# A later and grouped spread of the combine weights, and the second half's shared chunk one item earlier, in a layer-norm, expert-mix and routed-FFN kernel

## The chip, the cores and the metric

The kernel runs on one core of a Trainium2 chip. The metric is the device time of one execution in microseconds (us), the median of three runs. Engines have short names: PE (matmul), ACT (ScalarE), DVE (VectorE), POOL (GpSimd), SP (SyncE, which issues all DMAs here). Each has its own instruction stream, and they meet only through semaphores.

## What is computed

There are 1,024 tokens with 256 features. Block 1 normalises each token and sends it through a gated unit whose weights are one of four context matrices, chosen by the token's id. Block 2 normalises again, and adds a shared expert and 16 routed experts (intermediate width 96), of which each token takes the best 4.

```python
x = x + xattn(layernorm(x), ids, ctx, ctx, ctx)
x2 = layernorm(x)
scores = sigmoid(x2 @ router_w.T)
idx = top_k(scores + e_bias, 4)
w = scores[idx] / sum(scores[idx]); combine = scatter(w)      # (tokens, 16)
for e in range(16):
    g, u = split(x2 @ gate_up[e].T)
    acc += combine[:, e] * ((silu(g) * u) @ down[e].T)
x = x + acc + (silu(x2 @ sg.T) * (x2 @ su.T)) @ sd.T
```

## The kernel before

Every operand of a matmul is split into a high and a low part (`_hi`, `_lo`), and each product is three matmuls of 128 x 512: hi*lo, hi*hi, lo*hi. The tokens are two halves of 512 (`h` 0 and 1).

Block 1 is eight mixes (`mix(0)` to `mix(7)`), four for each of two layers, each with four context matrices of six matmuls. Block 2 runs over a list of 26 items `(h, c)`: chunk `c` 0 is the shared expert with the router's rows beside it, chunks 1 to 12 are 128 rows each of the routed experts' gate and up. An item has position `g` in the list; `place[h, c]` is the position of an item. The second half's shared chunk `(1, 0)` stands among the first half's routed chunks, so that its routing can be worked out in time; `place[1, 0]` is 9, `place[1, 1]` is 14. For item `g` the steps are:

- PE: `gate_or_up` for gate (6 matmuls) and up (6 matmuls), and `down` of item `g - 2` (6 matmuls).
- ACT: `silu_gate` on the gate's bank (L517), and `hid_high` (`h_hi` from `hid`, L527).
- DVE: `product` (`prod` = act_sb times the token's combine weight, L737), `hidden_2` (`hid` = prod times up, L750), `hid_low` (`h_lo` = hid - h_hi, L755).
- `up` of item `g` waits for `hid` of item `g - 2` (the bank), `gate` for its silu.

The combine weights of a half are made thus: `router` on PE, `score` on ACT (a sigmoid between two table loads), `mark_best` and `normalise_scores` on DVE (L688 to L719, a chain of small operations, each waiting for the one ahead), `combine_transposes` on PE (L922), `combine_rows` on ACT (L491 and L492: `combt`, then `comb_row`). For the first `BY_MATMUL` = 2 routed items of half 0 the weights are spread over the partitions by a matmul (`spread_weights`, L932) into a side bank; for the others SP writes `comb_row` to DRAM and reads it back by broadcast DMAs into `x` and `ids`.

Banks 4 and 5 are side banks. `side_order` is the list of their users in PE's order, and `wait_side_read` makes a user wait until the one before it in the same bank has been read.

The expert weights come in 15 pieces through four stage slots. ACT makes a piece's high part (`high_part`, L445), POOL its low part (`low_part`, L415, two halves of 128 x 512, each reading two SBUF tensors); the last six, pieces 9 to 14, are made by ACT between the items (`late_pieces`). POOL's own order is fixed: the low parts of pieces 9 and 10, then `rstd_of(3)`, then the low parts of 11 to 14. `rstd_of(3)` belongs to the second block-2 layer norm: `x1_transposes(1, .)` on PE (L865), `copy_x1` on ACT (L500), `tile_stats(3)` and `layer_norm_vars(3)` on DVE (L602, L608, L611), `rstd` on POOL (L421), `apply_norm(3)` on ACT and `layer_norm_apply(3)` on DVE (`shift` L617, then two tiles each, L469 and L625), `norm_transposes` on PE (L849), `x_high` and `x_low` (L452, L632), and then the gate of item `(1, 0)`.

In each engine's code the order is the order in which it is written; nothing reorders it.

Of the kernel before, what the change touches and what calls it, by code (L numbers as in the profile page):

```python
# [76 lines left out]
def build(nc, x_d, xt_d, ids_d, ctx_d, bias_d, gu_d, wd0_d, wd_d, consts_d, out_d):  # L77
# [4 lines left out]
    with ExitStack() as ctx:  # L82
# [80 lines left out]
        acc_done, out_ready = sem("acc_done"), sem("out_ready")  # L163


        early = 8
        items = [(0, c) for c in range(early + 1)] + [(1, 0)]
        items += [(0, c) for c in range(early + 1, ITEMS)] + [(1, c) for c in range(1, ITEMS)]
        N = len(items)
# [2 lines left out]
        side_order = [("n1", 0, 0, 4), ("n1", 0, 1, 5), ("n1", 1, 0, 4), ("n1", 1, 1, 5),  # L172
                      ("n2", 0, 0, 4), ("n2", 0, 1, 5), ("router", 0, 0, 5)]
        for g in range(1, N):
            if g == 1:
                side_order += [("combt", 0, 0, 4)]
            if g <= BY_MATMUL:
                side_order += [("spread", *items[g], 4 + g % 2)]
            if g == BY_MATMUL:
                side_order += [("x1", 1, 0, 5), ("x1", 1, 1, 4)]  # L180
            if g == place[1, 0] - 2:
                side_order += [("n2", 1, 0, 4), ("n2", 1, 1, 5)]
            if g == place[1, 0] + 1:
                side_order += [("router", 1, 0, 5)]
            if g == place[1, 1] - 1:
                side_order += [("combt", 1, 0, 5)]
        side_at = {u[:3]: n for n, u in enumerate(side_order)}

# [252 lines left out]
        def _(act):  # L441
# [124 lines left out]
            for g in range(1, N):  # L566
                if g == place[1, 0] - 1:
                    x_high("n2", 1, 0)
                    x_high("n2", 1, 1)
                if g == place[1, 0] + 2:  # L570
                    score(1)
                if g == place[1, 0]:
                    router_logits(1)
                if g == BY_MATMUL + 1:
                    copy_x1(1)
                silu_gate(g)
                if g == 1:
                    combine_rows(0)
                if g in late_pieces:
                    high_part(late_pieces[g])  # L580
                if g == place[1, 1] - 1:
                    combine_rows(1)
                hid_high(g)
                if g == 5:
                    apply_norm(3)

        @block.vector
        def _(dve):
# [216 lines left out]
            x_low("n2", 0, 1)  # L805
            pick(7, masked[1], [1])
            hidden_2(0)
            marks = mark_best(0)
            normalise_scores(0, marks)
            hid_low(0)  # L810
            pick(7, masked[1], [2, 3])
            add_block_1(7)
            for g in range(1, N):
                if g == place[1, 0] - 1:
                    x_low("n2", 1, 0)
                    x_low("n2", 1, 1)
                product(g)
                if g == place[1, 0] + 2:
                    marks = mark_best(1)
                hidden_2(g)  # L820
                if g == place[1, 1] + 1:
                    output(0)
                hid_low(g)
                if g == 3:
                    for t in range(TT):
                        tile_stats(3, t)
                    layer_norm_vars(3)
                if g == 5:
                    layer_norm_apply(3)
                if g == place[1, 0] + 2:  # L830
                    normalise_scores(1, marks)
# [3 lines left out]
        def _(pe):  # L835
# [173 lines left out]
                    1: lambda: (gate_or_up(0, False), gate_or_up(0, True), router(0))})  # L1009
            for g in range(1, N):  # L1010
                gate_or_up(g, False)
                if g == 1:
                    combine_transposes(0)
                gate_or_up(g, True)
                if g <= BY_MATMUL:
                    spread_weights(g)
                if g == place[1, 0] - 2:
                    norm_transposes("n2", 3, 1)
                if g == place[1, 0] + 1:
                    router(1)  # L1020
                if g == place[1, 1] - 1:
                    combine_transposes(1)

                if g >= LAG and downs_at[g - LAG]:
                    for n in downs_at[g - LAG]:
                        down(n)
                if g == BY_MATMUL:
                    x1_transposes(1, 0)
                    x1_transposes(1, 1)

# [46 lines left out]
```

## Time and profile before

| | us |
|---|---|
| median of 3 runs | 177.33 (177.27 to 177.39) |
| the profiled execution, its own time | 177.39 |
| its span, first to last instruction | 175.5 |
| PE busy | 170.0 (97%) |
| DVE busy | 111.8 (64%) |
| ACT busy | 68.8 (39%) |
| POOL busy | 39.2 (22%) |

The profile lists for each engine its busy time, then the chain of work that ended last, and for each group of instructions the busy time, the mean duration and the idle time ahead of it. A timeline row gives start, duration, engine, line, operation and tiles, and in brackets the idle time before it with what ended it. PE's rows overlap, since a matmul's end is modelled: its pace is read from the starts, and a matmul of 128 x 512 follows the one before after 0.23 us. The granted clock of PE is full throughout (2.4 GHz).

### The profile page before, as it was taken

Reading aid. Unit: us, or ns where it says so; the run is one execution under the profiler, and the core shown is the slowest. Engines: PE = TensorE matmul, PEld = TensorE weight load, DVE = VectorE, ACT = ScalarE, POOL = GpSimd, SP = SyncE. Lnnn points to the kernel's source line nnn. Section 1 sums busy time; section 2 is a strip of 40 time slices with the busy share of each in tenths; the row PEclk is TensorE's granted clock in tenths of the full one; section 3 lists DMA queues with packets and bytes.
Section 4 is the critical chain, followed back from the end, with each engine's and each line's share of the span. In section 5 each row is a group of like instructions: output and inputs, shape, how many; then the busy total and the mean of one; then the engine's idle time right before and its main releaser. Section 6 shows DMA issues by size and latency. Waiting matters only on the chain.

```text
span 175.5 us, 2246 instructions
## 1 busy us (share of the span) xinstructions
PE 170.0 (97%) x754; PEld 133.1 (76%) x754; DVE 111.8 (64%) x228; ACT 68.8 (39%) x109; POOL 39.2 (22%) x38
## 2 busy tenths in 40 slices
PE   7989999999999999999999999999999999999992
PEld 2468888888887888888887778888888888888871
DVE  0678897795586687687778453764854554444452
ACT  2463433333125865824554546251422222223320
POOL 3593020684120008249293000000000000000000
PEclk9999999999999999999999999999999999999999
DMA  4999004074400004942112100004271221200003
GB/s 148 271 417 329 8 0 121 0 220 138 120 0 4 0 9 149 273 123 72 46 60 60 60 0 4 0 7 160 83 256 59 83 71 64 63 8 0 0 2 120
DMA packets 7451, 15.83 MB, mean 90 GB/s; under 512 B 1296, under 2 KB 1904, under 8 KB 7312
## 3 DMA queue, kind: packets, MB, share of 16 engines
q1 hardware_dynamic: 7440, 15.69, 27.9%
q8 instruction: 6, 0.10, 0.2%
q14 instruction: 5, 0.04, 0.1%
HBM read 14.57 MB, written 1.11 MB: 89 GB/s over the span
## 4 chain that ended last, share of the span: by engine, by line
PE 93%; DMA 3%; SPq 1%; ACT 1%; issue 0%; DVE 0%; DVEq 0%
PE bank L887 26%; PE bank L970 14%; PE bank L968 13%; PE bank L969 13%; PE bank L991 7%; PE bank L988 7%; PE bank L989 7%; DMA stage<-ctx_d 3%; PE bank L849 1%; PE bank L914 1%; PE bank L964 1%; PE bank L965 1%; PE bank L865 1%; PE bank L922 0%; ACT ctx_hi L445 0%; ACT xn_hi L452 0%
## 5 line engine op out<-in xcount | busy, mean ns | idle before, releaser
L970 PE MATMUL bank<-xn_lo,gu_hi 128*128 128x512 f32 (+1 forms) x104 | 41.0, 395 | 0.0
L968 PE MATMUL bank<-xn_hi,gu_lo 128*128 128x512 f32 x96 | 38.1, 397 | 0.0
L969 PE MATMUL bank<-xn_hi,gu_hi 128*128 128x512 f32 x96 | 37.9, 395 | 0.0
L527 ACT ACTIVATE h_hi<-hid 128x512 fp32r<-128x512 f32 (+1 forms) x26 | 16.4, 632 | 42.1 <-DVE hid L750 42.1
L755 DVE TENSOR_TENSOR h_lo<-hid,h_hi 128x512 fp32r<-128x512 f32 (+1 forms) x26 | 21.5, 828 | 16.8 <-ACT h_hi L527 16.8
L517 ACT ACTIVATE act_sb<-bank 128x512 f32<-128x512 f32 (+1 forms) x26 | 15.4, 594 | 20.8 <-PE bank L970 20.8
L970 PEld LDWEIGHTS bank<-xn_lo,gu_hi 128*128 128x128 f32 (+1 forms) x104 | 19.4, 186 | 5.0
L415 POOL TENSOR_TENSOR gu_lo<-stage,gu_hi 128x512 fp32r<-128x512 f32 x12 | 16.7, 1414 | 21.9 <-ACT gu_hi L445 21.8
L969 PEld LDWEIGHTS bank<-xn_hi,gu_hi 128*128 128x128 f32 x96 | 18.0, 187 | 4.3
L968 PEld LDWEIGHTS bank<-xn_hi,gu_lo 128*128 128x128 f32 x96 | 18.0, 188 | 4.3
L653 DVE COPY_PREDICATED prod<-beyond,bank 128x512 f32<-128x512 uint8 x24 | 17.7, 738 | 4.9 <-PE bank L887 3.8
L988 PE MATMUL bank<-h_hi,wd_lo 128*128 128x512 f32 (+1 forms) x52 | 20.8, 401 | 0.0
L991 PE MATMUL bank<-h_lo,wd_hi 128*128 128x512 f32 (+1 forms) x52 | 20.6, 397 | 0.0
L989 PE MATMUL bank<-h_hi,wd_hi 128*128 128x512 f32 (+1 forms) x52 | 20.5, 395 | 0.0
L750 DVE TENSOR_TENSOR hid<-prod,bank 128x512 f32<-128x512 f32 x24 | 16.5, 687 | 2.3 <-PE bank L970 0.5
L737 DVE TENSOR_TENSOR prod<-act_sb,ids 128x512 f32<-128x512 f32 x10 | 7.6, 765 | 13.1 <-ACT act_sb L517 10.5
L737 DVE TENSOR_TENSOR prod<-act_sb,x 128x512 f32<-128x512 f32 x12 | 9.3, 779 | 8.5 <-ACT act_sb L517 8.5
L887 PE MATMUL bank<-xn_hi,ctx_hi 128*128 128x512 f32 x32 | 12.8, 400 | 0.8 <-ACT xn_hi L452 0.8
L887 PE MATMUL bank<-h_hi,ctx_hi 128*128 128x512 f32 x32 | 12.9, 404 | 0.0
L887 PE MATMUL bank<-xn_lo,ctx_hi 128*128 128x512 f32 x32 | 12.7, 398 | 0.0
L887 PE MATMUL bank<-h_lo,ctx_hi 128*128 128x512 f32 x32 | 12.6, 395 | 0.0
L887 PE MATMUL bank<-h_hi,ctx_lo 128*128 128x512 f32 x32 | 12.6, 395 | 0.0
(85 smaller groups left out, 219.8 us busy)
## 6 DMA issues: line engine op xcount, KB each, us to landing
stage<-gu_d SPq DMA_DIRECT2D x6, 512.0 KB, 3.6
stage<-wd_d SPq DMA_DIRECT2D x3, 512.0 KB, 5.3
x<-comb_d SPq DMA_DIRECT2D x8, 192.0 KB, 2.9
ids<-comb_d SPq DMA_DIRECT2D x7, 192.0 KB, 3.0
stage<-ctx_d SPq DMA_DIRECT2D x4, 256.0 KB, 5.8
xt<-xt_d SPq DMA_DIRECT2D x1, 1024.0 KB, 10.2
x<-comb_d SPq DMA_DIRECT2D x8, 128.0 KB, 2.9
ids<-comb_d SPq DMA_DIRECT2D x6, 128.0 KB, 3.1
```

The lines of the kernel that those rows point to most:

```text
L415: ins = nc.gpsimd.tensor_tensor(lo[:, s], st[:, s], hi[:, s].bitcast(F32), ALU.subtract)
L653: nc.vector.copy_predicated(prod[:, n % 2], beyond[:, e - 1, h * HALF:(h + 1) * HALF], ring_bank("z", n, e)[:]).then_inc(z_picked, 1)
L737: nc.vector.tensor_tensor(prod[:, g % 2], act_sb[:, g % 2], rows, ALU.mult).then_inc(prod_done, 1)
L750: nc.vector.tensor_tensor(hid[0:w, g % 2], src, up_bank(g)[0:w, :], ALU.mult).then_inc(hid_done, 1)
L755: nc.vector.tensor_tensor(h_lo[0:w, slot[g]], hid[0:w, g % 2], h_hi[0:w, slot[g]].bitcast(F32), ALU.subtract).then_inc(hlo_done, 1)
L887: return nc.tensor.matmul(ring_bank("z", n, e)[:], (ctx_hi, ctx_lo)[a][:, e, k, f], parts[k][b], start=start, stop=stop)
L968: nc.tensor.matmul(out[:], gu_lo[:, cols], xn_hi[:, h, k], start=(k == 0), stop=False)
L969: nc.tensor.matmul(out[:], gu_hi[:, cols], xn_hi[:, h, k], start=False, stop=False)
L970: ins = nc.tensor.matmul(out[0:rows, :], gu_hi[:, wide], xn_lo[:, h, k], start=False, stop=(k == KC - 1))
L988: nc.tensor.matmul(acc[k][:], wd_lo[0:w, c, cols], hi, start=(c == 0), stop=False)
L989: nc.tensor.matmul(acc[k][:], wd_hi[0:w, c, cols], hi, start=False, stop=False)
L991: ins = nc.tensor.matmul(acc[k][:], wd_hi[0:w, c, cols], lo, start=False, stop=(c == ITEMS - 1))
```

## The change

No operation is added or removed; waits and places move.

- `early` goes from 8 to 7: item `(1, 0)` has position 8 instead of 9, and what hangs on that position (`norm_transposes("n2", 3, 1)`, `x_high`, `x_low`, `router(1)`, `score(1)`, `mark_best(1)`) moves one item earlier. `combine_transposes(1)` and `combine_rows(1)` are now at position 12.
- `combine_transposes(0)` moves from between gate and up of item 1 to between gate and up of item 2, into bank 5. Both spread matmuls stand behind up of item 2, in banks 4 and 5.
- On ACT `combine_rows(0)` follows the silu of item 2, and `hid_high(1)` follows it; piece 9's high part now comes ahead of them.
- On DVE `hid_low(0)` and one `pick` stand ahead of `mark_best(0)`; before they stood behind `normalise_scores(0)`.
- `x1_transposes(1, .)` moves from behind item 2 to behind item 3, `copy_x1(1)` behind the silu of item 3, and `tile_stats(3)` from behind item 3 to behind item 4. `apply_norm(3)` and `layer_norm_apply(3)` stay behind item 5.

```diff
@@ -163,7 +163,7 @@
-        early = 8
+        early = 7
@@ -172,17 +172,16 @@
         for g in range(1, N):
-            if g == 1:
-                side_order += [("combt", 0, 0, 4)]
-            if g <= BY_MATMUL:
-                side_order += [("spread", *items[g], 4 + g % 2)]
             if g == BY_MATMUL:
-                side_order += [("x1", 1, 0, 5), ("x1", 1, 1, 4)]
+                side_order += [("combt", 0, 0, 5)]
+                side_order += [("spread", *items[n], 3 + n) for n in range(1, BY_MATMUL + 1)]
+            if g == BY_MATMUL + 1:
+                side_order += [("x1", 1, 0, 4), ("x1", 1, 1, 5)]
@@ -571,16 +570,18 @@
+                silu_gate(g)
+                if g == BY_MATMUL:
+                    combine_rows(0)
+                    hid_high(1)
                 if g == BY_MATMUL + 1:
                     copy_x1(1)
-                silu_gate(g)
-                if g == 1:
-                    combine_rows(0)
                 if g in late_pieces:
                     high_part(late_pieces[g])
-                if g == place[1, 1] - 1:
+                if g == place[1, 1] - 2:
                     combine_rows(1)
-                hid_high(g)
+                if g > 1:
+                    hid_high(g)
@@ -805,10 +806,11 @@
             hidden_2(0)
+            hid_low(0)
+            pick(7, masked[1], [2])
             marks = mark_best(0)
             normalise_scores(0, marks)
-            hid_low(0)
-            pick(7, masked[1], [2, 3])
+            pick(7, masked[1], [3])
@@ -821,7 +823,7 @@
-                if g == 3:
+                if g == 4:
                     for t in range(TT):
                         tile_stats(3, t)
@@ -1009,22 +1011,23 @@
                 gate_or_up(g, False)
-                if g == 1:
+                if g == BY_MATMUL:
                     combine_transposes(0)
                 gate_or_up(g, True)
-                if g <= BY_MATMUL:
-                    spread_weights(g)
+                if g == BY_MATMUL:
+                    for n in range(1, BY_MATMUL + 1):
+                        spread_weights(n)
```

DVE, from `hidden_2(0)` on, before; the names are those of the steps above, and L688 to L719 are the routing chain:

```order
L750 TENSOR_TENSOR hid<-act_sb,bank 96x512
L688 TENSOR_TENSOR biased<-scores,bias 128x4x16
...
L715 TENSOR_TENSOR comb_parts<-weight,winv 128x4x16
L717 CAST comb_parts<-comb_parts 128x4x16
L719 TENSOR_TENSOR comb_parts<-comb_parts 128x4x16
L755 TENSOR_TENSOR h_lo<-hid,h_hi 96x512
L653 COPY_PREDICATED prod<-beyond,bank 128x512 x2
```

and now, on the same engine:

```order
L751 TENSOR_TENSOR hid<-act_sb,bank 96x512
L756 TENSOR_TENSOR h_lo<-hid,h_hi 96x512
L654 COPY_PREDICATED prod<-beyond,bank 128x512
L689 TENSOR_TENSOR biased<-scores,bias 128x4x16
...
L716 TENSOR_TENSOR comb_parts<-weight,winv 128x4x16
L718 CAST comb_parts<-comb_parts 128x4x16
L720 TENSOR_TENSOR comb_parts<-comb_parts 128x4x16
L654 COPY_PREDICATED prod<-beyond,bank 128x512
```

The `h_lo` of item 0, which waits for ACT's `h_hi`, and one pick moved ahead of the whole routing chain.

ACT, from the `h_hi` of item 0 on, before:

```order
L527 ACTIVATE h_hi<-hid 96x512
L517 ACTIVATE act_sb<-bank 128x512
L491 ACTIVATE combt<-bank 32x512
L492 ACTIVATE comb_row<-bank 16x512
L445 ACTIVATE gu_hi<-stage 128x1024
L527 ACTIVATE h_hi<-hid 128x512
```

and now:

```order
L526 ACTIVATE h_hi<-hid 96x512
L516 ACTIVATE act_sb<-bank 128x512
L444 ACTIVATE gu_hi<-stage 128x1024
L516 ACTIVATE act_sb<-bank 128x512
L490 ACTIVATE combt<-bank 32x512
L491 ACTIVATE comb_row<-bank 16x512
L526 ACTIVATE h_hi<-hid 128x512
```

Piece 9's high part (`gu_hi<-stage`), which releases POOL's low part of it, stands right behind the silu of item 1, and the two copies behind the silu of item 2.

DVE around the statistics of the last layer norm, before (L602 are the statistics, L617 and L625 its application):

```order
L755 TENSOR_TENSOR h_lo<-hid,h_hi 128x512
L602 BN_STATS stats<-x 128x6 x4
L608 BN_AGGR meanvar<-stats 128x2 x4
L611 TENSOR_SCALAR vareps<-meanvar 128x4
L737 TENSOR_TENSOR prod<-act_sb,x 128x512
L750 TENSOR_TENSOR hid<-prod,bank 128x512
L755 TENSOR_TENSOR h_lo<-hid,h_hi 128x512
L737 TENSOR_TENSOR prod<-act_sb,ids 128x512
L750 TENSOR_TENSOR hid<-prod,bank 128x512
L755 TENSOR_TENSOR h_lo<-hid,h_hi 128x512
L617 SCALAR_TENSOR_TENSOR shift<-meanvar,rstd 128x4
L625 TENSOR_SCALAR xn<-x,meanvar,rstd 128x256 x2
```

and now:

```order
L603 BN_STATS stats<-x 128x6 x4
L609 BN_AGGR meanvar<-stats 128x2 x4
L612 TENSOR_SCALAR vareps<-meanvar 128x4
L738 TENSOR_TENSOR prod<-act_sb,ids 128x512
L751 TENSOR_TENSOR hid<-prod,bank 128x512
L756 TENSOR_TENSOR h_lo<-hid,h_hi 128x512
L618 SCALAR_TENSOR_TENSOR shift<-meanvar,rstd 128x4
L626 TENSOR_SCALAR xn<-x,meanvar,rstd 128x256 x2
```

Between statistics and application there is one item (item 5) instead of two (4 and 5).

## Rows read from the trace of the kernel before

**Rows 1.** The page, part 1: busy time and share of the span of each engine

```profile
PE 170.0 (97%) x754; PEld 133.1 (76%) x754; DVE 111.8 (64%) x228; ACT 68.8 (39%) x109; POOL 39.2 (22%) x38
```

**Rows 2.** Busy time by stretch; columns as the header has them

```profile
core 0: us, PE busy (x) PEld busy (x) DVE busy (x) ACT busy (x) POOL busy (x), PEclk, DMA share, GB/s
9.50:172.30 162.80, 162.65 (x726) 129.94 (x726) 107.93 (x213) 64.63 (x103) 34.57 (x27) 1.00 0.25 81
```

**Rows 3.** Timeline of PE, item 1 and the last norm's transposes (start us, duration us)

```profile
61.15 0.40 PE L968 MATMUL bank<-xn_hi,gu_lo 128*128 128x512 f32 x1
...
62.55 0.60 PE L922 MATMUL bank<-consts_sb,comb_parts 128*48 128x128 f32 x4
...
74.13 0.39 PE L968 MATMUL bank<-xn_hi,gu_lo 128*128 128x512 f32 x1
...
89.52 1.03 PE L849 MATMUL bank<-consts_sb,xn 128*128 128x128 f32 x8
90.31 0.48 PE L988 MATMUL bank<-h_hi,wd_lo 128*128 128x512 f32 x1
```

**Rows 4.** Timeline of DVE, the routing chain of half 0 and behind it

```profile
58.76 0.23 DVE L688 TENSOR_TENSOR biased<-scores,bias 128x64 f32<-128x64 f32 x1 [0.65 <-ACT scores L483]
...
61.26 0.23 DVE L715 TENSOR_TENSOR comb_parts<-weight,winv 128x64 f32<-128x64 f32 x1
...
61.75 0.23 DVE L719 TENSOR_TENSOR comb_parts<-comb_parts 128x64 fp32r<-128x64 f32 x1
...
61.89 0.68 DVE L755 TENSOR_TENSOR h_lo<-hid,h_hi 96x512 fp32r<-96x512 f32 x1
...
62.49 1.57 DVE L653 COPY_PREDICATED prod<-beyond,bank 128x512 f32<-128x512 uint8 x2
```

**Rows 5.** Timeline of ACT, item 0 and item 1

```profile
60.04 0.63 ACT L527 ACTIVATE h_hi<-hid 96x512 fp32r<-96x512 f32 x1
...
62.75 0.60 ACT L517 ACTIVATE act_sb<-bank 128x512 f32<-128x512 f32 x1 [2.08 <-PE bank L970]
...
63.25 0.59 ACT L491 ACTIVATE combt<-bank 32x512 fp32r<-32x512 f32 x1
...
64.47 1.06 ACT L445 ACTIVATE gu_hi<-stage 128x1024 fp32r<-128x1024 f32 x1
```

**Rows 6.** Timeline of POOL, halves of low parts one by one

```profile
11.74 1.29 POOL L411 TENSOR_TENSOR ctx_lo<-stage,ctx_hi 128x512 fp32r<-128x512 f32 x1
...
65.61 1.30 POOL L415 TENSOR_TENSOR gu_lo<-stage,gu_hi 128x512 fp32r<-128x512 f32 x1 [14.51 <-ACT gu_hi L445]
...
66.88 1.29 POOL L415 TENSOR_TENSOR gu_lo<-stage,gu_hi 128x512 fp32r<-128x512 f32 x1
...
78.44 1.28 POOL L415 TENSOR_TENSOR gu_lo<-stage,gu_hi 128x512 fp32r<-128x512 f32 x1
...
79.68 1.75 POOL L415 TENSOR_TENSOR gu_lo<-stage,gu_hi 128x512 fp32r<-128x512 f32 x1
```

**Rows 7.** Timeline of DVE, operations that ran beside POOL's, and one that didn't

```profile
6.27 0.17 DVE L611 TENSOR_SCALAR vareps<-meanvar 128x2 f32<-128x2 f32 x1
...
12.77 0.28 DVE L611 TENSOR_SCALAR vareps<-meanvar 128x4 f32<-128x4 f32 x1
...
67.10 1.62 DVE L755 TENSOR_TENSOR h_lo<-hid,h_hi 128x512 fp32r<-128x512 f32 x1 [0.70 <-ACT h_hi L527]
...
79.02 1.26 DVE L755 TENSOR_TENSOR h_lo<-hid,h_hi 128x512 fp32r<-128x512 f32 x1 [0.70 <-ACT h_hi L527]
```

**Rows 8.** Timelines of DVE and ACT, the last layer norm

```profile
74.98 1.40 DVE L602 BATCH_NORM_STATS2 stats<-x 128x6 f32<-128x256 f32 x4
...
77.63 0.69 DVE L750 TENSOR_TENSOR hid<-prod,bank 128x512 f32<-128x512 f32 x1
...
84.86 0.15 DVE L617 SCALAR_TENSOR_TENSOR shift<-meanvar,rstd 128x4 f32<-128x4 f32 x1
...
85.05 1.10 ACT L469 ACTIVATE xn<-x,shift,rstd 128x256 f32<-128x256 f32 x2 [1.68 <-DVE shift L617]
```

More of the change, by code:

```diff
@@ L573, in _ @@
                     router_logits(1)
+                silu_gate(g)
+                if g == BY_MATMUL:
+                    combine_rows(0)
+                    hid_high(1)
                 if g == BY_MATMUL + 1:
                     copy_x1(1)
-                silu_gate(g)
-                if g == 1:
-                    combine_rows(0)
                 if g in late_pieces:
                     high_part(late_pieces[g])
-                if g == place[1, 1] - 1:
+                if g == place[1, 1] - 2:
                     combine_rows(1)
-                hid_high(g)
+                if g > 1:
+                    hid_high(g)
                 if g == 5:
@@ L1020, in _ @@
                     router(1)
-                if g == place[1, 1] - 1:
+                if g == place[1, 1] - 2:
                     combine_transposes(1)
@@ L1026, in _ @@
                         down(n)
-                if g == BY_MATMUL:
+                if g == BY_MATMUL + 1:
                     x1_transposes(1, 0)
```

## The prediction

> **What bounds the kernel now.** I read the page's busy times first: PE 170.0 of 175.5 us, DVE next with 111.8 [rows 1]. Then the busy time by stretch: from 9.50 us, where the first mix starts, to 172.30, where the last `down` ends, PE is busy 162.65 of 162.80 us at full clock [rows 2]. PE waits for nobody in all of the stretch that the change touches. Two things follow. The change adds and removes no matmul, so PE's sum stays, and what any reordering there can give back is at most those 0.15 us. And each engine that feeds PE is on time with an unknown slack: the question is only which of those slacks the change uses up. So I read timelines, row by row, at the two places where the change moves a producer against PE: the routing chain of half 0 and the last layer norm.
>
> **How DVE and POOL meet.** This decides both places. POOL's halves of low parts take 1.28 to 1.30 us. The half at 66.88 ends at 68.17 [rows 6]; the `h_lo` that DVE began at 67.10 took 1.62 us instead of 0.69 and ended at 68.72, 0.55 behind POOL's end. The one at 79.02 ended at 80.28, 0.56 behind the end (79.72) of the half from 78.44 [rows 6, 7]. In turn POOL's next half, recorded from 79.68, took 1.75 us: it had waited while DVE's was served. So they take turns, whole instructions long, and the one that waits gets the next turn. Does it hold for tiny operations? The one row that tells: `vareps`, four columns, at 12.77 took 0.28 and ended at 13.05, behind the POOL half that ended at 13.03; with POOL away it takes 0.17 [rows 6, 7]. I take it that it does.
>
> The Trainium skill says the same of the mechanism ("SBUF — State Buffer", section "Who interferes with whom"): DVE and GpSimd share a pair of ports under an exclusive lock for a whole instruction, which an operation with two SBUF inputs needs, and also `cast` and `tensor_scalar` in their fast modes, while one with a single SBUF input outside these modes passes. The 1.62 and 1.26 us rows agree. By this rule the routing chain's cast is held like its neighbours; were it free, the first term below would be 0.25 lower.
>
> **Part 1, the routing chain.** Before, it runs from 58.76 to 61.98, that is 3.22 us, its first operation with two full SBUF inputs near the end (L715) 2.50 in, its last 2.99 in [rows 4]. Now `hid_low(0)` stands ahead, and waits for ACT's `h_hi`, done at 60.67 because ACT has its table loads first [rows 5]. So `h_lo` 60.71, pick at 61.31 (0.60 behind, as 61.89 to 62.49), 0.79 for the pick (half of 1.57), chain from 62.10 [rows 4]. Alone it would end at 65.32.
>
> It isn't alone. On ACT piece 9's high part now follows the silu of item 1: that silu is at 62.75, its follower 0.50 later, so 63.25, plus 1.06 gives 64.31 [rows 5]. POOL begins 0.08 later (65.53 to 65.61 before), at 64.39: halves until 65.67 and then about 67.0 [rows 6]. Before, this came at 65.61, behind the chain's end. Now the chain is at 64.60 with L715. It is held to 65.67 and ends at about 65.76; POOL's second half takes the turn; the cast is held to 67.0, and the last operation (0.23, 0.26 behind it) ends at **67.35**.
>
> PE wants this at its transposes. They were at 62.55; six matmuls take 1.40 (61.15 to 62.55) and two groups (up of 1, gate of 2) now stand ahead: 65.35 [rows 3]. The wait is 67.35 - 65.35 = 2.0, plus some 0.15 for the release and the weight load that is no longer hidden: **2.15 us**. Nothing else moves with it: gate 3 needs silu 1, up 3 needs `hid` 1, which is far behind. Bounds: 0.2 if nothing is held (65.32 against 65.35 less 0.23 for the early weight load), 2.3 at the top. Nearest to the `vareps` row is the held case.
>
> What stands behind: ACT copies `combt` (0.6) and `comb_row` (0.6) starting 0.70 behind the transposes' start (62.55 to 63.25), done at +1.9; the second spread's weight load is due at +1.84 and waits for the second copy since it uses the same bank [rows 3, 5]. **0.1 us**, between 0 and 0.2. The broadcast DMAs start 4.9 us later than before and their first user, item 3, has some 1.5 us in hand.
>
> **Part 2, the last layer norm.** Its transposes move one item earlier on PE. Item 4's gate starts at 74.13 in both orders, as the same work precedes it; the transposes were at 89.52, and an item is 18 matmuls, 4.20 us, so they are due at 85.33 and end 0.79 later, 86.12 [rows 3]. (All times here are without the 2.25 us of part 1, which shift PE and what follows it alike.) Their inputs:
> - x1's transposes now end at about 74.3 on PE; ACT's two copies, piece 11's high part (1.06), `h_hi` of item 3 and the silu of item 4 follow, 0.5 to 0.6 each, so `hid` of item 4 is at 77.85, against 77.63 before [rows 5, 8].
> - `h_lo` 1.39 behind (77.63 to 79.02): 79.24; statistics 0.60 behind: 79.84, against 74.98 before [rows 7, 8].
> - `hid` of item 5 is 2.65 behind the statistics (74.98 to 77.63), its `h_lo` 1.39 on: 83.88. POOL's low part of piece 11, queued behind `rstd(3)`, is 3.46 behind them (74.98 to 78.44): 83.30, halves until 84.58 and, after a turn for DVE, from 85.0 to 86.3 [rows 6 to 8].
> - So `h_lo` is held until 84.58 and ends at 85.13; `shift` asks just as POOL's second half has the turn, is done at 86.35; ACT's two tiles take 1.10 from 0.04 behind it: 87.5. PE's last transposes end at 87.8.
>
> 87.8 - 86.12 is **1.65 us**. If the tiny `shift` isn't held: ACT 85.25 to 86.35, end 86.6, 0.45 us. If nothing is held, `shift` is at 84.5 and PE waits for nothing. Before, `shift` stood at 84.86 and PE came at 89.52 [rows 3, 8]: 3.4 us behind ACT's end.
>
> **Other moves, costed at nothing.** `combine_transposes(1)` keeps its distance of four items to item (1, 0); its rows reach DVE an item earlier, where PE lost nothing before (0.15 us in all [rows 2]). The shared chunk's matmuls and the tail are the same work in the same pairs.
>
> **Sum** against the profiled execution's own 177.39 us (median 177.33): 177.39 + 2.15 + 0.1 + 1.65 = **181.3 us**.
>
> **Rivals.**
> - *Only one turn is lost to POOL in one of the two places* (an operation slips in ahead of POOL's second half, or `shift` does): 2.15 + 0.1 + 0.45 = 2.7, or 1.05 (the chain ends at 66.25) + 0.1 + 1.65 = 2.8: about 180.1. For it: the turns depend on some 0.05 us (`shift` at 85.06 against POOL at 85.0).
> - *Only large operations are held.* Part 1 costs 0.3, part 2 0.45: 178.1. Against it speaks the 0.28 us row; for it, that this is one row.
> - *Not slower*: ACT or the piece's release comes later than I have it. From 0.9 us later on (POOL behind 65.3) the routing chain ends free at 65.32, and with the norm's POOL half behind 84.5 `h_lo` is free and `shift` ends by 84.7; what is left is 0.1 to 0.3: 177.6. The silu at 62.75, which sets POOL's start, doesn't move, which speaks against it.
> - *A third wait*: between the norm's transposes and the gate of item (1, 0) DVE must still do `h_lo` of item 6 and two `x_low` with POOL's last pieces beside it. I find some 0.8 us in hand; another lost turn of 1.28 gives 0.5 to 1.2 more: 182.3.
>
> **How the numbers follow.** Forecast 0.45 (by itself 180.6 to 181.7), one turn fewer 0.20, only large ones held 0.12, not slower 0.13, third wait 0.08, faster 0.02 (no row shows a PE idle worth more than 0.15 us). What a measurement here can tell from no change is 0.2%, 0.35 us. From 177.8 to 182.5 leaves out the not-slower case, faster, and a little above: 0.17. Faster 0.02, within 0.2% 0.13, slower 0.85.
>
> **What would show it.** In the profile after: PE idle about 2 us ahead of the combine transposes, released by DVE's `comb_parts`; L716, L718 or L720 with 1 us or more instead of 0.2, ending behind a POOL half; `shift` (L618) at about 1.3 us; PE idle again ahead of L851, released by `xn`. Wrong is the forecast if these operations keep 0.2 us with a POOL half beside them, if the part for piece 9 starts later than 65.3, or if PE's idle time lies ahead of other lines.

## The result, and the profile after

The changed kernel is slower: 184.32 us (median of 4 runs, 183.72 to 184.50) against 177.36 (177.27 to 177.78), a ratio of 1.036 with a 95% interval of 1.033 to 1.039. The forecast was 181.3 and its range ended at 182.5. The sign and both places are right; the size is not, and the second place has nearly all of the miss. The profiled execution took 183.77 us, span 181.8, so 6.38 more than the one of before.

In the code of after, the DVE and ACT lines read here stand one line off those of before (L715 is now L716, L491 is L490), PE's two lines off (L849 is now L851, L988 is L990).

The page's busy row, engine by engine (busy us, share of the span, instructions), answers to [rows 1]:

```profile
PE 172.0 (95%) x754; PEld 134.4 (74%) x754; DVE 113.9 (63%) x228; ACT 69.0 (38%) x109; POOL 39.0 (21%) x38
```

PE has the same 754 matmuls and 2.0 us more busy time, DVE 2.1 more. Nothing was added, so these are the same instructions taking longer.

The waits (engine, line, what it waited for: us in total, times, the longest), of PE's the two that are new:

```profile
PE bank L851 <- DVE xn L626: 2.9, 2, 2.3
...
PE bank L924 <- DVE comb_parts L720: 1.7, 1, 1.7
```

They are the combine transposes (L924) and the last norm's transposes (L851): the two places that the prediction names, with its releasers.

PE by stretch (from:to, length, PE busy with its instructions, granted clock, DMA share, GB/s), to be read against [rows 2], where PE is busy all the time at full clock:

```profile
57.00:74.00 17.00, 15.27 (x71) 1.00 0.12 31
74.00:95.00 21.00, 18.12 (x80) 0.92 0.45 128
95.00:178.00 83.00, 83.00 (x363) 1.00 0.16 52
```

1.73 us idle in the first stretch, 2.88 in the second, none behind. The second stretch has something else too: a granted clock of 0.92. In windows of one microsecond:

```profile
90.00:91.00 1.00, 0.43 (x5) 0.79 0.06 16
91.00:92.00 1.00, 1.00 (x5) 0.50 0.00 0
...
94.00:95.00 1.00, 1.00 (x6) 1.00 0.01 4
```

PE idles from 87.45, does four small matmuls, idles again, and then is granted 0.50, which is 1.2 GHz, for about 3 us (the two rows left out, from 92.00 to 94.00, have 0.50 too; those from 87.00 to 90.00 have 1.00). Only three to five matmuls start in a microsecond at 0.50.

**The first place.** PE's timeline (start, duration, engine, line, operation, tiles, shapes, idle time before with its releaser) around the combine transposes and the two spread matmuls (L934), answering to [rows 3]:

```profile
65.12 0.40 PE L972 MATMUL bank<-xn_lo,gu_hi 128*128 128x512 f32 x1
67.25 0.62 PE L924 MATMUL bank<-consts_sb,comb_parts 128*48 128x128 f32 x4 [1.73 <-DVE comb_parts L720]
...
69.10 0.68 PE L934 MATMUL bank<-combt,pick_rows 128*128 128x512 f32 x2
```

and DVE's at the end of the chain, answering to [rows 4]:

```profile
64.42 1.32 DVE L716 TENSOR_TENSOR comb_parts<-weight,winv 128x64 f32<-128x64 f32 x1
65.78 1.16 DVE L718 CAST comb_parts<-comb_parts 128x64 fp32r<-128x64 f32 x1
66.97 0.23 DVE L720 TENSOR_TENSOR comb_parts<-comb_parts 128x64 fp32r<-128x64 f32 x1
```

Beside it POOL has its two halves of piece 9's low part, from 64.38 to 66.89:

```profile
64.38 2.51 POOL L414 TENSOR_TENSOR gu_lo<-stage,gu_hi 128x512 fp32r<-128x512 f32 x2 [13.27 <-ACT gu_hi L444]
```

The first of these DVE operations took 0.23 us in before [rows 4], and the cast 0.19:

```profile
61.52 0.19 DVE L717 CAST comb_parts<-comb_parts 128x64 fp32r<-128x64 f32 x1
```

Now they take 1.32 and 1.16: each waits for one POOL half. The transposes were due at 65.35 (65.12 + 0.23) and start at 67.25.

**The second place.** DVE's timeline from the statistics to the norm's application, answering to [rows 8]:

```profile
81.80 1.40 DVE L603 BATCH_NORM_STATS2 stats<-x 128x6 f32<-128x256 f32 x4
...
85.84 1.27 DVE L756 TENSOR_TENSOR h_lo<-hid,h_hi 128x512 fp32r<-128x512 f32 x1 [0.70 <-ACT h_hi L526]
87.03 1.23 DVE L618 SCALAR_TENSOR_TENSOR shift<-meanvar,rstd 128x4 f32<-128x4 f32 x1
88.18 2.71 DVE L626 TENSOR_SCALAR xn<-x,meanvar,rstd 128x256 f32<-128x256 f32 x2
```

POOL's, where the four halves are the low parts of pieces 11 and 12, both queued behind `rstd(3)`:

```profile
83.90 1.39 POOL L420 TENSOR_TENSOR rstd<-vareps,power 128x4 f32<-128x4 f32 x1 [8.65 <-DVE vareps L612]
85.27 5.48 POOL L414 TENSOR_TENSOR gu_lo<-stage,gu_hi 128x512 fp32r<-128x512 f32 x4
```

ACT's share of the norm, and then PE's rows:

```profile
88.30 1.09 ACT L468 ACTIVATE xn<-x,shift,rstd 128x256 f32<-128x256 f32 x2 [2.48 <-DVE shift L618]
```

```profile
87.05 0.40 PE L972 MATMUL bank<-xn_lo,gu_hi 128*128 128x512 f32 x1
89.76 0.63 PE L851 MATMUL bank<-consts_sb,xn 128*128 128x128 f32 x4 [2.32 <-DVE xn L626]
90.95 1.12 PE L851 MATMUL bank<-consts_sb,xn 128*128 128x128 f32 x4 [0.56 <-DVE xn L626]
91.72 0.77 PE L990 MATMUL bank<-h_hi,wd_lo 128*128 128x512 f32 x1
...
94.24 0.40 PE L970 MATMUL bank<-xn_hi,gu_lo 128*128 128x512 f32 x1
```

There are four DVE instructions here and four POOL halves, and each DVE instruction waits for one half: `h_lo`, the four-column `shift`, and the two tiles of `xn`, 2.71 us for two. In before the four halves ended at 84.39, ahead of `shift` at 84.86 [rows 8], and `shift` and `xn` waited for nobody:

```profile
78.44 5.95 POOL L415 TENSOR_TENSOR gu_lo<-stage,gu_hi 128x512 fp32r<-128x512 f32 x4
```

Two of the norm's four tiles are DVE's. PE waits for each of them, and gets the second at 90.89, when ACT's two have been done since 89.39.

| where the 6.38 us went | us | from |
|---|---|---|
| wait at the combine transposes | 1.87 | gate of item 4 at 76.00 instead of 74.13 |
| wait at the norm's transposes | 3.65 | next matmul (L990) due 87.28 + 0.79 = 88.07, starts 91.72 |
| of this by the low clock | 0.37 | last four transposes to L990: 0.77 instead of 0.40 |
| six `down` matmuls at the low clock | 1.04 | 91.72 to 94.24 is 2.52, instead of 1.48 |
| sum | 6.56 | PE's last matmul starts 6.38 later (178.18, before 171.80); the other -0.18 is spread over PE's pace and isn't placed |

### The profile page after: what moved, and what is told of

It reads as the page before. It is cut to its first block, busy times and chain, and to the rows that moved or that the text cites. A ratio compares the mean times of both kernels' runs of the same rounds, so it can differ in the third digit from the quotient of the medians.

```text
span 181.8 us, 2248 instructions
## 1 busy us (share of the span) xinstructions
PE 172.0 (95%) x754; PEld 134.4 (74%) x754; DVE 113.9 (63%) x228; ACT 69.0 (38%) x109; POOL 39.0 (21%) x38
## 4 chain that ended last, share of the span: by engine, by line
PE 83%; DVE 10%; ACT 2%; DMA 2%; issue 1%; DVEq 0%
PE bank L889 25%; PE bank L972 12%; PE bank L971 11%; PE bank L970 11%; PE bank L990 6%; PE bank L991 6%; PE bank L993 6%; DMA x<-x_d 2%; PE bank L851 2%; DVE stats L603 2%; DVE xn L626 1%; PE bank L916 1%; PE bank L966 1%; PE bank L967 1%; PE bank L867 1%
## 5 line engine op out<-in xcount | busy, mean ns | idle before, releaser
L756 DVE TENSOR_TENSOR h_lo<-hid,h_hi 128x512 fp32r<-128x512 f32 (+1 forms) x26 | 20.1, 772 | 20.0 <-ACT h_hi L526 20.0
L990 PE MATMUL bank<-h_hi,wd_lo 128*128 128x512 f32 (+1 forms) x52 | 21.4, 411 | 0.0
L991 PE MATMUL bank<-h_hi,wd_hi 128*128 128x512 f32 (+1 forms) x52 | 21.0, 403 | 0.0
L738 DVE TENSOR_TENSOR prod<-act_sb,x 128x512 f32<-128x512 f32 x12 | 8.3, 690 | 11.0 <-ACT act_sb L516 11.0
L738 DVE TENSOR_TENSOR prod<-act_sb,ids 128x512 f32<-128x512 f32 x10 | 6.9, 691 | 10.5 <-ACT act_sb L516 10.5
L889 PE MATMUL bank<-xn_hi,ctx_lo 128*128 128x512 f32 x32 | 12.6, 395 | 0.0
```

The source lines that it names most:

```text
L756: nc.vector.tensor_tensor(h_lo[0:w, slot[g]], hid[0:w, g % 2], h_hi[0:w, slot[g]].bitcast(F32), ALU.subtract).then_inc(hlo_done, 1)
L889: return nc.tensor.matmul(ring_bank("z", n, e)[:], (ctx_hi, ctx_lo)[a][:, e, k, f], parts[k][b], start=start, stop=stop)
L990: nc.tensor.matmul(acc[k][:], wd_lo[0:w, c, cols], hi, start=(c == 0), stop=False)
L991: nc.tensor.matmul(acc[k][:], wd_hi[0:w, c, cols], hi, start=False, stop=False)
```

## The experiments

The theory to be tried has three parts: (1) the first wait is the routing chain's later start plus two POOL halves; (2) the second is DVE's four instructions, each held by a half of pieces 11 and 12, and it needs both the later norm and the earlier transposes; (3) the low clock follows from the idle time and costs 1.4 us by itself. The rivals: the second wait comes from the norm's new place alone (its chain of dependences, with POOL or without), the clock is the cause and not the result, and DVE's operations are long for another reason than POOL.

### One part undone: the routing chain first, or piece 9 later

`a_chain_first` is the changed kernel with DVE's order at item 0 as it was:

```diff
             hidden_2(0)
-            hid_low(0)
-            pick(7, masked[1], [2])
             marks = mark_best(0)
             normalise_scores(0, marks)
-            pick(7, masked[1], [3])
+            hid_low(0)
+            pick(7, masked[1], [2, 3])
```

> The changed kernel with one part undone: on DVE the routing chain of half 0 stands ahead of hid_low(0) and the picks again. Theory (the chain is late because it starts late, and then meets POOL's low part of piece 9): the chain runs from 58.8 to 62.0 us, free of POOL, and PE's wait ahead of the combine transposes (1.7 to 2.2 us in the changed kernel) is gone: L716 takes 0.23 us. The second wait, at the last norm's transposes, stays with its low clock. Time 1.9 us under the changed kernel: profiled 181.9 against its 183.77. Rival (the transposes' later place itself, or the spread's, costs PE the time): no change, 183.8.

Measured: 182.37 us (4 runs, 180.49 to 182.96) against 177.57, ratio 1.025 (1.019 to 1.031). The first wait is gone. The second is as it was, but the four executions differ, and that turned out to be the useful part. The fastest, 180.49, is the profiled one. Its PE, at the norm:

```profile
87.61 0.63 PE L850 MATMUL bank<-consts_sb,xn 128*128 128x128 f32 x4 [2.33 <-DVE xn L626]
88.80 0.66 PE L850 MATMUL bank<-consts_sb,xn 128*128 128x128 f32 x4 [0.56 <-DVE xn L626]
89.21 0.48 PE L989 MATMUL bank<-h_hi,wd_lo 128*128 128x512 f32 x1
...
90.69 0.39 PE L969 MATMUL bank<-xn_hi,gu_lo 128*128 128x512 f32 x1
```

The same idle times as in after (2.33 and 0.56), but the clock stayed full: 0.41 behind the last transposes and 1.48 for the six matmuls, where after has 0.77 and 2.52. The other three executions had a mean clock of 0.991, 0.991 and 0.981 and took 1.4 to 2.5 us longer. So, of two executions with the same idle time there, the clock came down in one and not in the other, and a fall costs 0.36 + 1.04 = 1.4 us.

`a_piece9` leaves DVE as changed and moves ACT's high part of piece 9, which releases POOL:

```diff
-            late_pieces = {1: 9, 2: 10, 3: 11, 5: 12, 6: 13, 7: 14}
+            late_pieces = {2: 10, 3: 11, 5: 12, 6: 13, 7: 14}
...
                     hid_high(1)
+                    high_part(9)
```

> The changed kernel with piece 9's high part moved on ACT from behind the silu of item 1 to behind hid_high(1), so that POOL's low part of it starts behind the routing chain; DVE's order is that of the changed kernel. Theory (the holding by POOL is the cost, not the chain's later start): L716 and L718 take 0.23 and 0.19 us instead of 1.32 and 1.16, the chain ends at 65.2, PE waits 0 to 0.2 us at the combine transposes, time 181.9 to 182.2. Rival (the chain's later start costs most of it): the chain ends past 66.5 and the time stays above 183.

Measured: 182.31 (182.03 to 183.40), ratio 1.028 (1.024 to 1.032). Its DVE, at the end of the chain:

```profile
64.69 0.22 DVE L717 TENSOR_TENSOR comb_parts<-weight,winv 128x64 f32<-128x64 f32 x1
...
65.18 0.23 DVE L721 TENSOR_TENSOR comb_parts<-comb_parts 128x64 fp32r<-128x64 f32 x1
```

The chain starts as late as in after (62.22, after 61.95), but without POOL beside it its end takes 0.2 us an operation, and PE has no wait there. So the first wait is POOL's two halves, and the later start by itself has used up the room and no more. The second wait (2.7) and the low clock remain.

### The same chain in the kernel before

`b_chain_late` is the kernel before with `hid_low(0)` and one pick ahead of the chain, and nothing else:

```diff
             hidden_2(0)
+            hid_low(0)
+            pick(7, masked[1], [2])
             marks = mark_best(0)
             normalise_scores(0, marks)
-            hid_low(0)
-            pick(7, masked[1], [2, 3])
+            pick(7, masked[1], [3])
```

> The kernel before with one part of the change alone: on DVE hid_low(0) and one pick ahead of the routing chain. ACT's order is that of before, so POOL starts piece 9 only behind the combine rows and holds nothing. Theory: the chain runs from 61.95 to 65.2 us, PE wants it at 62.5 and waits 2.7 us: 180.1, and L715 takes 0.23. That is what the change's later combine transposes (2.8 us of room) were to cover. Rival (the chain meets POOL here too): L715 and L717 over 1 us each, 182.

Measured: 180.16 (180.03 to 180.47) against 177.39, ratio 1.016 (1.013 to 1.019). Its waits and DVE's last operation of the chain:

```profile
PE bank L923 <- DVE comb_parts L719: 2.5, 1, 2.5
```

```profile
65.30 0.22 DVE L719 TENSOR_TENSOR comb_parts<-comb_parts 128x64 fp32r<-128x64 f32 x1
```

The chain is free of POOL and ends at 65.52 instead of 61.98 [rows 4]; of these 3.5 us 0.35 belong to the execution, whose first mix starts that much later (9.89 instead of 9.54), so 3.2 are the edit's. In before the chain had 0.57 us in hand (61.98 to 62.55), so PE's wait is 3.2 - 0.57 = 2.6; the trace has 2.5 of idle time. The change moved the transposes 2.8 us back (62.55 to 65.35), which pays for the late start but not for POOL's two turns.

### One side of the second place alone

`a_early8` gives item (1, 0) its old position in the changed kernel, so that the norm is as late as in after but PE comes 4.2 us later; `b_early7` gives it the new position in the kernel before, so that PE comes early and the norm is early as well. The first:

```diff
-        early = 7
+        early = 8
...
-            if g == place[1, 1] - 2:
+            if g == place[1, 1] - 1:
                 side_order += [("combt", 1, 0, 5)]
```

(and the same two positions for `combine_rows(1)` and `combine_transposes(1)`; `b_early7` has the reverse edits).

> The changed kernel with item (1, 0) back at position 9 and combine_transposes(1) back at position 13; all else as changed, the late statistics too. Theory (the norm ends at 90.9 us, and PE asks for it too early by one item): PE comes 4.2 us later, at about 91.4, waits for nothing there, and the clock stays full; only the wait of part 1 is left: 179.3. Rival (the low clock comes from the first wait, or the late statistics cost by themselves): 180.5 or more, with a stretch at half clock.

> The kernel before with item (1, 0) at position 8 and combine_transposes(1) at position 12, and nothing else of the change; statistics stay behind item 3, x1's transposes behind item 2. Theory: the norm's tiles are done at 86.15 us as before, and PE, one item early, wants the last pair at 85.9: a wait of 0.2 to 0.4 us, no low clock, 177.7. So an earlier place alone is cheap, and what costs is the later norm. Rival (the earlier place itself costs): 4 us or more, 181.

Measured: `a_early8` 179.89 (179.34 to 180.36), ratio 1.012 (1.008 to 1.016); `b_early7` 178.00 (10 runs, 177.44 to 178.35), ratio 1.002 (1.0003 to 1.004). DVE in `a_early8`:

```profile
87.82 1.25 DVE L618 SCALAR_TENSOR_TENSOR shift<-meanvar,rstd 128x4 f32<-128x4 f32 x1
88.99 2.76 DVE L626 TENSOR_SCALAR xn<-x,meanvar,rstd 128x256 f32<-128x256 f32 x2
```

and in `b_early7`:

```profile
84.63 0.15 DVE L617 SCALAR_TENSOR_TENSOR shift<-meanvar,rstd 128x4 f32<-128x4 f32 x1
84.71 0.73 DVE L625 TENSOR_SCALAR xn<-x,meanvar,rstd 128x256 f32<-128x256 f32 x2
```

In `a_early8` all four instructions are held (`h_lo` too, 1.26) as in after, and PE has no wait for `xn`: it comes behind them. What it costs, 2.3 us against the 177.57 of before, is the first wait (1.87 with what hangs on it) and one on `x_low`: two matmuls at 98.97 and 99.53 take 0.90 instead of 0.47, so 0.43. In `b_early7` the statistics have their old place, `rstd(3)` comes at 76.85, and the four halves (78.21 to 84.16) lie ahead of the norm, as in before. They hold `h_lo` of items 4 and 5 (1.25 and 1.54 us) and a `prod` (1.43), but `shift` and `xn` are free. Its PE, at the transposes:

```profile
85.26 1.15 PE L849 MATMUL bank<-consts_sb,xn 128*128 128x128 f32 x8
```

They were due at 85.09 and the next matmul starts at 86.17, 0.29 us later than without a wait (85.09 + 0.79 = 85.88), within the 0.2 to 0.4 that was expected; the list of waits doesn't have it, since a matmul's modelled end covers so short a gap. The measured 0.43 is of that size. Either side of the move alone costs 0.3 to 0.4 us; together they cost 4.7.

### POOL taken away from the second place

`a_no_low` is the changed kernel without POOL's subtractions for pieces 11 and 12; a one-column memset signals in their place (and a zero fill of the two low parts, not shown here, stands ahead of `rstd_of(2)`):

```diff
-            for n in range(early_pieces + 2, len(pieces)):
+            for n in (11, 12):
+                pool.wait_ge(w_hi, n + 1)
+                pool.wait_ge(slot_in[n % SLOTS], 16 * (n // SLOTS + 1))
+                nc.gpsimd.memset(piece_aps(n)[3].bitcast(F32)[:, 0:1], 0.0).then_inc(w_lo, 1)
+            for n in (13, 14):
                 low_part(n)
```

> The changed kernel without POOL's low parts of pieces 11 and 12 (gate and up weights of chunks 7 to 10 keep their high part only; a zero fill of the low parts early in an idle stretch of POOL and a one-column fill at their place stand in). DVE's, ACT's and PE's order are those of the changed kernel. Theory (POOL's halves hold h_lo of item 5, shift and both tiles of xn, in turns): L618 takes 0.15 us, L626 0.7 for two tiles instead of 2.71, the norm ends at 87.7, PE's wait of 3.65 us and the low clock behind it are gone: 179.1, 4.7 under the changed kernel's 183.77. Rival (the norm is late by its order alone): the tiles end past 89 and the time stays above 181.5.

Measured: 179.03 (178.96 to 179.06) against 177.26, ratio 1.009 (1.007 to 1.011). DVE:

```profile
85.77 0.69 DVE L762 TENSOR_TENSOR h_lo<-hid,h_hi 128x512 fp32r<-128x512 f32 x1 [0.70 <-ACT h_hi L532]
86.38 0.15 DVE L624 SCALAR_TENSOR_TENSOR shift<-meanvar,rstd 128x4 f32<-128x4 f32 x1
86.45 0.73 DVE L632 TENSOR_SCALAR xn<-x,meanvar,rstd 128x256 f32<-128x256 f32 x2
```

`h_lo` starts at 85.77 and 85.84 in the two kernels, so the dependences ahead are the same. Without POOL the norm is ready at 87.2 and PE doesn't wait for it: the transposes start at 87.20, 0.23 behind the matmul ahead of them. Between the two profiled executions that takes away 183.77 - 179.03 = 4.74 us, which is the second wait and the low clock of the table (3.65 + 1.04); between the medians it is 5.3. It leaves the first wait (179.03 - 177.26 = 1.77). The rival that the norm's place alone did it is worth nothing here, though it has used up all the room.

`a_both_gone` joins this with `a_chain_first`'s order:

> The changed kernel with both causes removed: on DVE the routing chain ahead of hid_low(0), as before the change, and POOL's low parts of pieces 11 and 12 left out (chunks 7 to 10 keep only their high part). Theory (the two waits and the clock behind the second are the whole of the 7 us): 177.2 to 177.5, no wait of PE over 0.2 us from the first mix on. Rival (the grouped spread, the later x1 transposes or the moved copies cost something too): 178 or more.

Measured: 177.57 (10 runs, 177.36 to 178.04) against 177.39, ratio 1.0007 (0.999 to 1.002). PE waits for nobody from the first mix on. The two places are the whole loss, and the other moves of the change cost nothing that can be measured.

### The clock by itself

`a_fill` keeps every wait and gives PE something to do ahead of the norm's transposes, with results that nobody reads:

```diff
                 banks = [side_wait(what, h, k) for k in range(KC)]
+                if n == 3:
+                    for _ in range(11):
+                        nc.tensor.matmul(banks[0][:], warm[:, 0:P], warm[:], start=True, stop=True)
```

> The changed kernel with 11 more matmuls (bf16, 128 x 512, of zeros, into a side bank that the transposes then overwrite) on PE ahead of the last norm's transposes, where PE sat idle for 2.5 us. They end before the norm's tiles are ready. Theory (the clock fell to half behind PE's idle stretch): the clock stays at full, the six matmuls behind the transposes take 1.5 us instead of 2.5 and the last four transposes 0.4 instead of 0.8: 182.3, 1.4 under the changed kernel. Rival (the clock fell for another reason, or the wait alone makes the cost): 183.8, with a stretch at half clock.

Measured: 182.49 (182.31 to 182.60), ratio 1.029 (1.027 to 1.031). PE:

```profile
87.58 2.32 PE L850 MATMUL bank<-warm 128*128 128x512 bf16 x10
89.74 0.66 PE L854 MATMUL bank<-consts_sb,xn 128*128 128x128 f32 x4
91.02 0.66 PE L854 MATMUL bank<-consts_sb,xn 128*128 128x128 f32 x4 [0.62 <-DVE xn L626]
...
92.92 0.40 PE L973 MATMUL bank<-xn_hi,gu_lo 128*128 128x512 f32 x1
```

(One of the eleven matmuls has no record.) The transposes start at 89.74 and 91.02 (after: 89.76 and 90.95), and the next gate at 92.92 instead of 94.24: 1.3 us by the clock alone, with the waits unchanged. With PE busy in the gap the clock didn't fall, in any of the four executions (mean clock 0.997 to 1.0; 0.991 or 0.981 in all 23 executions on record of after): the fall follows from the idle time and lengthens the loss; it doesn't cause the waits.

### The statistics in their old place

`a_stats3` puts `tile_stats(3)` back behind item 3:

```diff
-                if g == 4:
+                if g == 3:
                     for t in range(TT):
                         tile_stats(3, t)
```

> The changed kernel with the last norm's statistics back behind item 3 on DVE; x1's transposes and copies stay where the change has them. Theory (what decides is which POOL half meets the norm, not when the statistics are done): rstd is 2.7 us earlier, but POOL's four halves of pieces 11 and 12 then end at 88.5 and hold h_lo of items 4 and 5; shift at about 89.0, the tiles at 90.3, a wait of 2.5 us instead of 3.65: 182.6, or 181.6 if the clock holds. Rival (the statistics' place is the whole of part 2): the norm is ready at 87, no wait, 179.1.

Measured: 181.99 (181.58 to 183.10), ratio 1.028 (1.023 to 1.032). DVE:

```profile
83.44 1.26 DVE L756 TENSOR_TENSOR h_lo<-hid,h_hi 128x512 fp32r<-128x512 f32 x1 [0.70 <-ACT h_hi L526]
84.63 1.78 DVE L738 TENSOR_TENSOR prod<-act_sb,ids 128x512 f32<-128x512 f32 x1
...
87.83 1.51 DVE L756 TENSOR_TENSOR h_lo<-hid,h_hi 128x512 fp32r<-128x512 f32 x1 [0.70 <-ACT h_hi L526]
89.33 0.72 DVE L626 TENSOR_SCALAR xn<-x,meanvar,rstd 128x256 f32<-128x256 f32 x2
```

`rstd(3)` is 2.4 us earlier (81.50), and POOL's four halves move ahead with it. They meet other instructions, `h_lo` and `prod` of the items, and the norm that follows is free but late, at 90.1 on DVE: PE still waits 2.1. An earlier norm doesn't help while the four halves go ahead of it and the DVE work in front pays the turns. Who reads only the norm's rows sees nothing amiss (`shift` 0.15, both `xn` tiles 0.72); the loss is in the rows ahead. The clock stayed full in three of the four executions.

### Which instructions are held

`ports` computes nothing of the reference. POOL does 40 subtractions of 128 x 512 in a row; DVE runs 13 forms twice beside them and twice alone, among them:

```python
nc.vector.tensor_tensor(two_sbuf_4[:, r], src_a[:, 0:4], src_b[:, 0:4], ALU.mult)
nc.vector.tensor_scalar(ptr_256[:, r], src_a[:, 0:256], scal[:, 0:1], scal[:, 1:2], ALU.subtract, ALU.mult)
nc.vector.tensor_scalar(ptr_psum_256[:, r], bank[:, 0:256], scal[:, 0:1], scal[:, 1:2], ALU.subtract, ALU.mult)
```

> A measurement of its own, nothing of the reference is computed (the output is zeros). POOL runs 40 halves as in a low part (128 x 512, two SBUF inputs) back to back; DVE runs 13 forms, twice beside them and twice behind them. Theory (POOL holds DVE's operations of two SBUF inputs and all tensor_scalar and cast forms from SBUF, with immediates or with per-row scalars, whatever their size; it doesn't hold those with a PSUM input, copy_predicated, bn_stats and the reduction): beside POOL two_sbuf_512, two_sbuf_4, stt_4, imm_512, imm_256, ptr_256, imm_4 and cast_64 take 1.1 to 1.8 us, the others what they take alone. Rival 1 (only the larger ones, or only those at double pace, are held): ptr_256 0.41 and imm_4 0.17 beside POOL too. Rival 2 (the per-row scalars are what is held): ptr_256 and ptr_psum_256 held, imm_256 not.

DVE's timeline beside POOL, and then alone (the POOL row is 50.37 us for 40, 1.26 each):

```profile
14.45 1.35 DVE L159 TENSOR_SCALAR ptr<-src_a,scal 128x256 f32<-128x256 f32 x1
15.72 0.54 DVE L160 TENSOR_SCALAR ptr_psum<-bank,scal 128x256 f32<-128x256 f32 x1
16.17 0.77 DVE L161 TENSOR_SCALAR imm<-src_a 128x4 f32<-128x4 f32 x1
16.86 0.18 DVE L162 CAST cast<-src_a 128x64 fp32r<-128x64 f32 x1
16.96 1.22 DVE L163 SCALAR_TENSOR_TENSOR stt<-src_a,src_b 128x4 f32<-128x4 f32 x1
...
59.82 0.41 DVE L159 TENSOR_SCALAR ptr<-src_a,scal 128x256 f32<-128x256 f32 x1
```

| form | beside POOL, us | alone, us |
|---|---|---|
| two SBUF inputs, 512 columns | 1.73, 0.77 | 0.69 |
| two SBUF inputs, 4 columns (L155) | 1.21 | 0.15 |
| scalar_tensor_tensor, 4 columns (form of `shift`) | 1.22 | 0.16 |
| tensor_scalar, row scalars, 256 columns (form of `xn`) | 1.35 | 0.41 |
| tensor_scalar, constants, 512 columns | 0.97 | 0.42 |
| tensor_scalar, constants, 256 columns | 1.35 | 0.29 |
| tensor_scalar, constants, 4 columns | 0.77 | 0.16 |
| cast, 64 columns | 0.18 | 0.19 |
| one input in PSUM: tensor_tensor 512; tensor_scalar 256 | 0.68; 0.54 | 0.68; 0.54 |
| copy_predicated; statistics; reduce | 0.72; 0.41; 0.20 | 0.72; 0.42; 0.21 |

A held instruction waits for the POOL instruction under way, whatever its own size: four held ones end 1.14 to 1.27 us apart (14.53, 15.80, 16.94, 18.18), against POOL's 1.26. One that asks in the middle of it pays only the rest, as the four columns at 16.17 do (0.77), and 512 columns with constants (0.97); both are under the 1.1 that was expected. What has its input in PSUM, the statistics and the reduction aren't held at all. One form isn't held though the theory has it: the cast, at 16.86, right as a held instruction ends (16.94), took what it takes alone, while the same form took 1.16 in after (L718). Whether it slipped into the turn of the one ahead or is held only at some moments isn't settled by these rows.

## Why the prediction was right or wrong

- **PE sets the time, and nothing is to be gained**: right. Nothing in the change gave PE back any time, and in `a_both_gone`, where it waits for nobody, the ratio is 1.0007.
- **DVE and POOL take turns, tiny operations too**: right, and now on more than one row: 1.32, 1.16 and 1.23 us in after, the table of `ports`, and 0.15 for the same `shift` with POOL away.
- **Part 1, 2.15 + 0.1**: right in its mechanism, and near in size. The chain's last operation ends at 67.20 (forecast 67.35), the transposes start at 67.25 (67.5), and item 4 is 1.87 late. `a_piece9` shows POOL to be the cause and the bound "if nothing is held" to be zero, since the transposes then have no idle time ahead of them. The 0.15 for release and weight load was 0.05 (67.20 to 67.25), and the 0.1 for the second spread was about 0.05: L934 starts at 69.10, 0.23 behind the matmul before it, and the two take 0.52 instead of 0.47 (the next starts at 69.62).
- **Part 2, `h_lo` and `shift`**: right to a tenth. Less the 1.87 by which everything is late, `shift` ends at 86.39; the forecast has 86.35. ACT's two tiles end at 87.52 on the same count, forecast 87.5.
- **Part 2, the step that failed**: "ACT's two tiles take 1.10 from 0.04 behind it: 87.5. PE's last transposes end at 87.8". It follows ACT's half of `layer_norm_apply(3)` and takes DVE's half, two `xn` tiles in SBUF that take 0.73 for both where nothing holds them, to be hidden. The halves of piece 12 stand in POOL's queue right behind those of piece 11 (four halves in one row from 85.27), and the prediction didn't put them beside the norm. So each of the two tiles lost a turn: 2.71 instead of 0.73. DVE ends last, at 89.02 on the same count, 1.5 behind ACT. The term of 1.65 measures 3.65 - 0.37 = 3.28 at full clock. `a_no_low` takes POOL away and the wait is gone.
- **Part 2, the term that wasn't there**: PE's clock. The sum takes PE at full pace on both sides of its waits. After 2.3 us idle, four transposes and 0.56 idle it ran at 1.2 GHz: 0.37 + 1.04 = 1.4 us. `a_fill` shows the size with all waits kept.
- **The sum**: 3.9 was forecast; part 1 was 0.38 too high, part 2 1.63 too low in its wait and 1.41 in its clock: 3.9 - 0.38 + 1.63 + 1.41 = 6.56, against the 6.56 of the table above.
- **Other moves cost nothing**: right (`a_both_gone`).
- **The rivals**: one turn fewer, only large operations held and not slower were all on the cheap side. The one above the forecast, a third wait on `x_low`, didn't come in after; it appears as 0.43 us in `a_early8`. The range had no case in which more than `h_lo` and `shift` lose a turn at the norm, and ended 1.8 below the time.

The rule that the prediction cites from the Trainium skill ("SBUF — State Buffer", section "Who interferes with whom") lets a DVE instruction with one SBUF input outside the fast modes pass. The same section names `cast` and `tensor_scalar` as forms that can take the shared ports. With its input in PSUM the `xn` form passes (0.54 both ways), where rule and row agree. With its input in SBUF it is held (1.35 instead of 0.41). Is it in a fast mode there? With constants the same size takes 0.29, so it may look slow. But alone it is 0.13 us faster from SBUF than from PSUM, although PSUM costs a `tensor_tensor` of 512 columns nothing (0.68 against 0.69). And 0.13 is half of the 0.27 that 256 columns take with two SBUF inputs (0.69 - 0.15 for 508), just as constants take 0.13 for 256 columns (0.42 - 0.29). So the rows point to the fast pace with a longer fixed part, and then the rule agrees; no row has this form at a second size, which would show it. The cast's rows go both ways.

## What to carry to other kernels

When a move makes a producer later and its consumer earlier, price it against the sum of both, at each engine that makes part of the input, the smaller part too: here either side alone cost 0.3 to 0.4 us, and together they cost 4.7 us. Beside a queue of POOL instructions that read SBUF, count up to one POOL instruction for every DVE instruction that has two inputs in SBUF or is a tensor_scalar from SBUF, however small, and look up how many are queued, not only the next. And a wait of two to three microseconds in a full PE stream can cost again by the clock, here 1.4 us where it did.

## What the runs showed of the hardware that wasn't expected

- A held DVE instruction can cost a whole POOL instruction (1.26 us), even with four columns: 0.15 us becomes 1.21 to 1.23. A tensor_scalar from SBUF is held with constants (0.29 us alone) and with row scalars (0.41 alone).
- After an idle time in the middle of a full stream PE was granted 0.50 of its clock for about 3 us, at 1.4 us of cost, and this differs from execution to execution. It fell in all 23 executions on record of after (2.32 + 0.56 us of idle in the profiled one). It did not in the profiled one of `a_chain_first`, with 2.33 + 0.56 us, while the other three of that kernel have a lower mean clock. `a_stats3`, with 2.1 us idle, kept it in three of four. The length of the idle time alone doesn't decide: `b_chain_late`, with 2.47 us at the first place, kept the full clock in all four (0.997 to 1.0), as after did behind its first wait of 1.73 us (1.00 in its stretch). The Trainium skill ("TensorE: Matmul & The Clock Gate", section "Part 1: The HAM clock gate") says of a kernel's start that the number of matmuls at the low clock varies from run to run of the same kernel; the four executions of `a_chain_first`, with mean clocks of 1.0, 0.991, 0.991 and 0.981, show the like in the middle of a stream. Eleven matmuls without a use kept it full (`a_fill`), without bringing the norm any earlier.
- No version beat the kernel before: its PE was idle for 0.15 us only, and `a_both_gone`, the best of those that keep the change's other moves, is level with it and leaves out work.
